# Two recurrences in four spans: 512 steps written out, and the place of the input projection in joint steps

**Profiler page.** The page is one execution under the profiler, slowest core; times in us unless marked ns, Lnnn a source line. Parts: engine busy times, 40 slices in busy tenths (PEclk is TensorE's granted clock), DMA queues, the critical chain, the costliest instruction groups (busy, mean ns, idle before and its releaser), DMA issues. The chain is left out here.

```text
span 11605.0 us, 623960 instructions
## 1 busy us (share of the span) xinstructions
PE 10536.0 (91%) x285961; PEld 8358.6 (72%) x285967; DVE 4723.3 (41%) x19229; ACT 2404.3 (21%) x10971; POOL 313.6 (3%) x739
## 2 busy tenths in 40 slices
PE   6777789999999889999999889999999889999999
PEld 3444438888888648888888558888888457777776
DVE  2222224444444324444444334444444233333333
ACT  1111102222222102222222112222222111111111
POOL 0000000000000000000000000000000000000000
PEclk9999999999999999999999999999999989999999
DMA  2000160000000250000000330000000520000000
GB/s 83 24 31 25 72 250 5 5 5 5 5 5 5 102 208 5 5 5 5 5 5 5 157 154 5 5 5 5 5 5 5 205 110 6 6 6 6 8 6 13
DMA packets 67625, 455.74 MB, mean 39 GB/s; under 512 B 8833, under 2 KB 8833, under 8 KB 39778
## 3 DMA queue, kind: packets, MB, share of 16 engines
q1 hardware_dynamic: 50658, 381.17, 8.4%
q10 hardware_dynamic: 9216, 16.78, 0.4%
q0 software_dynamic: 5120, 16.78, 0.4%
HBM read 364.30 MB, written 50.40 MB: 36 GB/s over the span
## 5 line engine op out<-in xcount | busy, mean ns | idle before, releaser
L119 PE MATMUL bank<-weights,h_gru 128*2 128x128 f32 x131072 | 4145.3, 277 | 307.4 <-issue 261.3
L119 PEld LDWEIGHTS bank<-weights,h_gru 128*2 128x2 f32 x131072 | 3502.0, 112 | 720.4 <-issue 337.3
L119 PE MATMUL bank<-weights,h_leaky 128*2 128x128 f32 (+1 forms) x65536 | 2278.0, 277 | 341.2 <-ACT h_leaky L613 265.8
L119 PEld LDWEIGHTS bank<-weights,h_leaky 128*2 128x2 f32 (+1 forms) x65536 | 1799.7, 98 | 698.1 <-ACT h_leaky L613 555.5
L119 PE MATMUL bank<-weights,rh_run 128*2 128x128 f32 (+1 forms) x65536 | 2263.6, 278 | 29.9 <-issue 4.9
L119 PEld LDWEIGHTS bank<-weights,rh_run 128*2 128x2 f32 (+1 forms) x65536 | 1657.0, 98 | 579.6 <-DVE rh_run L701 524.3
L699 DVE STREAM_TRANSPOSE r_t_run<-bank 128x128 f32<-128x128 f32 x2048 | 649.2, 317 | 1250.8 <-PE bank L119 1241.5
L728 DVE STREAM_TRANSPOSE l_t_run<-bank 128x128 f32<-128x128 f32 x2048 | 649.0, 317 | 773.6 <-PE bank L119 659.7
L720 DVE STREAM_TRANSPOSE h_t_run<-bank 128x128 f32<-128x128 f32 x2048 | 649.1, 317 | 667.7 <-PE bank L119 655.2
L608 ACT ACTIVATE l_gate_and_h_run<-l_t_run 128x8 f32<-128x8 f32 x2048 | 444.4, 217 | 1943.3 <-DVE l_t_run L728 1943.3
L703 DVE STREAM_TRANSPOSE z_t_run<-bank 128x128 f32<-128x128 f32 x2048 | 649.1, 317 | 396.9 <-PE bank L119 192.2
(11 more groups left out here) (159 smaller groups left out, 4283.3 us busy)
## 6 DMA issues: line engine op xcount, KB each, us to landing
weights<-in_w_key SPq DMA_DIRECT2D x64, 2048.0 KB, 8.2
weights<-in_w_value SPq DMA_DIRECT2D x64, 2048.0 KB, 13.0
ada_w_run<-in_w SPq DMA_DIRECT2D x16, 1024.0 KB
xin_run<-expert_in SPq DMA_DIRECT2D x64, 256.0 KB, 12.9
expert_out<-yo_run ACTq DMA_DIRECT2D x64, 256.0 KB, 10.1
weights<-in_wg SPq DMA_DIRECT2D x12, 1024.0 KB, 14.8
weights<-in_ug SPq DMA_DIRECT2D x12, 1024.0 KB, 21.9
acts<-in_x SPq DMA_DIRECT2D x8, 1024.0 KB, 19.8
```

The source lines that it names most:

```text
L119: last = pe.matmul(bank[32 * j:32 * j + m, 0:P], states[:, q, :], w[:, q, j * P:(j + 1) * P], start=False, stop=(q == KC - 1), tile_positi ...
```

**Starting point.**

| what | value |
|---|---|
| time, median of 3 runs | 11572.88 us (11572.09 to 11589.41) |
| the profiled execution's own time | 11606.82 us |
| its span in the profile | 11605.0 us |
| PE busy (matmul) | 10536.0 us, 91% of the span |
| DVE busy | 4723.3 us, 41% |
| ACT busy | 2404.3 us, 21% |
| instructions executed | 623960 |
| mean granted clock of PE | 0.967 |

**Computes.**

```python
def leaky_step(h, z_t):                                   # layer 0
    gate = sigmoid(h @ Wh.T + z_t @ Wz.T + b)
    return tanh(h * (1.0 - alpha) + gate * z_t)

def gru_step(h, xzt, xrt, xht):                           # layer 2; x.t = seq @ W. for all positions
    z = sigmoid(xzt + h @ U_z + vz)
    r = sigmoid(xrt + h @ U_r + vr)
    hh = tanh(xht + (r * h) @ U + vh)
    return (1.0 - z) * h + z * hh

x = x + leaky(x); x = x + experts(x); x = x + gru(x); x = x + adapted(x)   # out = einsum('btc,bco->bto', x, layer)
```

**Patch.** In `recurrences` the loops of PE, ACT and DVE over 16 iterations become Python loops, so that all 512 steps are written out and every semaphore is waited for with a constant; the loops of GpSimd and of the DMA queue stay. In joint calls the projection of the next block moves from the end of the step to between Z and the products with rh. The semaphore of each chain that counted two events per step is split in two, and some waits on DVE change their order. In the GRU-only call one output product stands in every step, in banks 6 and 7 in turn, and the products on zeros there are gone.

```diff
-            with pe.Fori(0, NI) as i:
+            def project_next(i, s, p):
+                g, q = s // KC, s % KC
+                if g in gates:
+                    if s == 0:
+                        pe.wait_ge(xp_g_in, i * 2 + p + 2)
+                    if s == L * KC:
+                        pe.wait_ge(xp_l_in, i * 2 + p + 2)
+                    if q == 0:
+                        pe.wait_ge(const_in[g], i * 2 + p + 2)
+                    project(pe, bank[g][1 - p], w_in[g], inputs(g, 1 - p), q)
+
+            for i in range(NI):
...
+                    if with_l and with_g:
+                        project_next(i, s, p)
                     if with_g:
                         pe.wait_ge(rh_ready, st + 1)
                         matvec(pe, bank[H][p], k.ug[:, H], rh[:, :, 0:B * (s + 1)]).then_inc(h_ps, 1)
...
-                    g, q = s // KC, s % KC
-                    if g in gates:
...
-                        project(pe, bank[g][1 - p], w_in[g], inputs(g, 1 - p), q)
+                    if not (with_l and with_g):
+                        project_next(i, s, p)
...
-                    elif outputs and u % (2 * KC) < KC:
...
+                    elif outputs:
+                        g, n = st // (2 * KC), st % (2 * KC)
+                        if n == 0 and g >= 2:
+                            pe.wait_ge(early_ready, g)
+                        b, q = n // KC, n % KC
+                        last = pe.matmul(k.banks[6 + g % 2][:, b * OT:(b + 1) * OT], k.layer[:, b, q, g % KC * P:(g % KC + 1) * P],
+                                         early_steps(i)[:, :, q, b], start=(n == 0), stop=(q == KC - 1), skip_group_check=True)
...
-            with act.Fori(0, NI) as i:
+            for i in range(NI):
...
-                        act.wait_ge(l_chain, 2 * st + 2)
+                        act.wait_ge(l_summed, st + 1)
...
-            with dve.Fori(0, NI) as i:
+            for i in range(NI):
...
-                        dve.wait_ge(cand, st + 1)
-                        dve.wait_ge(g_chain, st + 1)
                         if s == 0:
                             dve.wait_ge(g_added, i * 2 + p + 1)
+                        dve.wait_ge(g_kept, st + 1)
+                        dve.wait_ge(cand, st + 1)
                         dve.tensor_tensor_scan(pairs_at(k.h_gru, u + 1), times_g[:], add_g[:], 0.0, ALU.mult, ALU.add).then_inc(g_h, 1)
...
+                        dve.wait_ge(l_leaked, st + 1)
                         dve.wait_ge(l_gate, st + 1)
-                        dve.wait_ge(l_chain, 2 * st + 1)
-                        dve.tensor_tensor_scan(up[:], x_ring[:, p, 2 * S * s:2 * S * s + 2 * S], add_l[:], 0.0, ALU.mult, ALU.add).then_inc(l_chain, 1)
+                        dve.tensor_tensor_scan(up[:], x_ring[:, p, 2 * S * s:2 * S * s + 2 * S], add_l[:], 0.0, ALU.mult, ALU.add).then_inc(l_summed, 1)
```

More of the change, by code:

```diff
@@ L430, in recurrences @@
             add_l, up = (sb(n, [P, 2 * S]) for n in ("l_gate_and_h", "l_update"))
-            xp_l_in, x_ring_in, l_ps, l_pre, l_gate, l_chain, l_h, l_added = (sem("l_" + n) for n in (
-                "xp_in", "x_ring_in", "ps", "pre", "gate", "chain", "h", "added"))
+            xp_l_in, x_ring_in, l_ps, l_pre, l_gate, l_leaked, l_summed, l_h, l_added = (sem("l_" + n) for n in (
+                "xp_in", "x_ring_in", "ps", "pre", "gate", "leaked", "summed", "h", "added"))
         if with_g:
@@ L438, in recurrences @@
             rh = sb("rh", [P, KC, G * B])
-            xp_g_in, r_ps, z_ps, h_ps, pre_r, pre_z, pre_h, r_gate, z_gate, cand, rh_ready, g_chain, g_h, g_added = (sem("g_" + n) for n in (
-                "xp_in", "r_ps", "z_ps", "h_ps", "pre_r", "pre_z", "pre_h", "r_gate", "z_gate", "cand", "rh_ready", "chain", "h", "added"))
+            xp_g_in, r_ps, z_ps, h_ps, pre_r, pre_z, pre_h, r_gate, z_gate, cand, rh_ready, g_kept, g_h, g_added = (sem("g_" + n) for n in (
+                "xp_in", "r_ps", "z_ps", "h_ps", "pre_r", "pre_z", "pre_h", "r_gate", "z_gate", "cand", "rh_ready", "kept", "h", "added"))
         warm = sb("warm", [P, D], BF16)
@@ L561, in _ @@
                             last.then_inc(xw_ps, 1)
-                    elif outputs and u % (2 * KC) < KC:
[L564 to L571, removed]
+                    elif outputs:
[5 more added lines that the diff above has]
+                                         early_steps(i)[:, :, q, b], start=(n == 0), stop=(q == KC - 1), skip_group_check=True)
+                        if n == 2 * KC - 1:
                             last.then_inc(early_ps, 1)
@@ L575, in _ @@
                         for _ in range(3):
-                            pe.matmul(k.banks[2 if with_l else 6][0:B, :], warm[:, 0:B], warm[:, :], start=True, stop=True)
+                            pe.matmul(k.banks[2][0:B, :], warm[:, 0:B], warm[:, :], start=True, stop=True)
         @block.scalar
@@ L688, in _, with early_output @@
             dve.wait_ge(ready, 1)
-            with dve.Fori(0, NI) as i:
+            def early_output(g):
+                i, o = g // KC, g % KC
+                if o == 0:
+                    dve.wait_ge(early_stored, 16 * i + 16)
+                dve.wait_ge(early_ps, g + 1)
+                dve.scalar_tensor_tensor(o_sb[:].rearrange("p (t c b) -> p b t c", c=KC, b=B)[:, :, :, o],
+                                         early_steps(i)[:, :, o, :].rearrange("p t b -> p b t"), 2.0,
+                                         k.banks[6 + g % 2][:, 0:B * OT].rearrange("p (b t) -> p b t", b=B), ALU.mult, ALU.add).then_inc(early_ready, 1)
+            for i in range(NI):
                 for u in range(U):
@@ L705, in _ @@
                         dve.wait_ge(l_h, st + 1)
-                        dve.tensor_tensor(second(add_l[:]), at(k.h_leaky, before), leak[:], ALU.mult).then_inc(l_chain, 1)
+                        dve.tensor_tensor(second(add_l[:]), at(k.h_leaky, before), leak[:], ALU.mult).then_inc(l_leaked, 1)
                     if with_g:
[L708 to L716, removed]
+                        if outputs and st and st % (2 * KC) == 0:
+                            early_output(st // (2 * KC) - 1)
                         dve.wait_ge(z_gate, st + 1)
-                        dve.scalar_tensor_tensor(second(add_g[:]), second(times_g[:]), 1.0, h, ALU.subtract, ALU.mult, reverse0=True).then_inc(g_chain, 1)
+                        dve.scalar_tensor_tensor(second(add_g[:]), second(times_g[:]), 1.0, h, ALU.subtract, ALU.mult, reverse0=True).then_inc(g_kept, 1)
                         dve.wait_ge(h_ps, st + 1)
                         dve.transpose(th[:], bank[H][p][:, 0:P]).then_inc(pre_h, 1)
-                        dve.wait_ge(cand, st + 1)
-                        dve.wait_ge(g_chain, st + 1)
                         if s == 0:
                             dve.wait_ge(g_added, i * 2 + p + 1)
+                        dve.wait_ge(g_kept, st + 1)
+                        dve.wait_ge(cand, st + 1)
                         dve.tensor_tensor_scan(pairs_at(k.h_gru, u + 1), times_g[:], add_g[:], 0.0, ALU.mult, ALU.add).then_inc(g_h, 1)
@@ L737, in _ @@
                         dve.tensor_tensor(xw[:], k.banks[0][0:B, :], b2[:], ALU.add).then_inc(xw_ready, 1)
+            if outputs:
+                early_output(NI * KC - 1)
     clear_semaphores(nc, sems + with_l * [k.leaky_in] + with_g * [k.gru_in])
```

**Outcome.** New time over old: 0.9637, so faster.

The changed kernel takes 11156.44 us (median of 4 runs, 11151.46 to 11159.19) against 11572.49 us for the kernel before: ratio 0.9637, 95% interval 0.9621 to 0.9654. That is 416 us less where 607 us had been forecast; the time lies above the range. The profiled execution took 11154.14 us.

The account below looks back on a forecast made before the run. Each step was taken as a chain through PE, DVE and ACT with little slack, so PE's instruction stops cost in full. The sum 11573 - 507 - 50 - 50 = 10966 us gave a forecast of 10965 us, range 10840 to 11090.

Parts of the forecast that it names:

- the loop ends: Turns of the 32-step loops in all five spans: 15 x (6.6 + 3 x 8.0 + 3.2) = 507 us, nearly all expected back.
- a quicker hop: Leaky-only span, gate's end to scan's start: 0.1 us saved on each of 512 steps, 50 us.
- the projection's new place: Joint spans: moved into PE's 0.26 us wait for rh, the projection no longer delays R; at most 120 us, taken as 50.
- 8.0 for a joint turn: Joint spans: about 8.0 us lost where the loop turns round, from two ends read at 7.6 and 8.5.
- Constants and the new order should save 0.1 us: Leaky scan, begun 0.13 us after the gate against 0.03 at other hops: 0.1 us on each of 512 steps.
- The mean of 4.00 us over the 3.92 of undisturbed steps: Joint steps: this gap was taken to allow the projection's move at most 120 us.
- The output products: GRU-only span: respreading these products was counted as nothing.
- The strongest way to the other side: Code written out in full starves PE of instructions, ending near 11860 us; slower was given 0.03.
- The 0.35 us per step: Extra time on each of 2560 steps if PE starves of instructions, eating the gain and more.

**Why the prediction was half right.**

The forecast was 10965 us, 607 us less, in three terms: 507 us for the loop ends, 50 for a quicker hop (the time from the end of ACT's gate to the start of DVE's scan) in the leaky step, 50 for the projection's new place. Measured were 416 us less. The main cause is that the change also writes two waits at each scan in the other order, which took back 113 us; the projection's 50 us did not come either.

- **The loop ends: right in mechanism, somewhat high in size.** A loop of 32 steps stopped PE at every turn, in joint spans by 2.98 and 2.10 us, and behind the stops its products ran at a granted clock of 0.50, so that those with rh (r times the state) took 1.94 us instead of 1.06. Written out, no such stop is left and the clock there is 1.00. Taken over all 15 turns of each span, a turn of the kernel before cost 6.5 us in the leaky-only span, 7.2 in the joint ones and 3.2 in the GRU-only one, 470 us together; the forecast had 8.0 for a joint turn, from two of 45. With the loops alone written out, the five spans take 150 + 343 + 49 = 542 us less than before (leaky 1289.3 to 1139.0, joint 6487.6 to 6144.6, GRU 2095.9 to 2046.7); 48 of them are the leaky steps themselves, 2.322 to 2.227 us (medians) on 511. That leaves 494 us for the loops, some 460 of them at the turns and the rest in joint steps between them. The Trainium skill, in "Runtime: NRT & Kernel Launch", section "Instruction fetch mechanics", says that prefetch is sequential and that a taken branch whose target is not in the current window forces a fetch before execution goes on. The trace agrees in that PE's stops of over 1 us in joint steps stood at the loop ends alone and went with the branch; that they are fetches it does not show, its only word for them is "issue".
- **"Constants and the new order should save 0.1 us": the step that failed.** The order of the waits was taken for a gain, and looked at only for the leaky scan. Constants alone do save 0.1 us: with the loops alone written out and the gate's wait still first, the leaky scan's idle time fell from 0.38 to 0.28 us. The new order took 0.07 of that back. The leaky scan saved 0.03 us per step instead of 0.1. The GRU's scan, which had carried the right wait before, lost: its idle time went from 584.7 to 726.2 us over 2048 steps, 0.07 us each on the last link of the step, and no term of the sum had that.
- **What the order cost: the main cause of the shortfall.** With the gate waits written first again and nothing else changed, the spans of the changed kernel shrink by 36 us (leaky), 44 (joint) and 33 (GRU), 113 together, and the kernel took 11032.35 us, which lies in the range of the forecast. With the projection put back as well it took 11005.33 us against 11168.48 on the same chip, 163 us less; that is both edits together. The order has its limit on the path: swapping the waits in the kernel before, with its loops, lengthened the scan's idle time by 158 us and the kernel by only about 46.
- **The projection's 50 us, worth nothing.** The projection computes the inputs of the next block of steps, and the change puts it into PE's wait for rh. That its loads fit there was right: the weight loads for the products with rh start 0.05 us after rh as before. But the end of the joint step was not held by the projection: put back to the end, the joint spans took 6200.4 us against 6198.2, PE merely waiting in the other place. The mean of 4.00 us over the 3.92 of undisturbed steps was taken for a cost of the projection; away from the loop ends the median step was 3.97 us, so 3.92 was that of the quickest steps and not the usual one. With quick scans, steps over their median of 3.97 us remain wherever the projection stands; what makes them is only seen as "issue", 15.1 us in 1900 with the gate waits first, and stays open.
- **What balanced it, by luck.** The output products, one per step in place of two in four of eight, were counted as nothing. With the gate waits first they shorten the GRU-only span from 2047 to 2020 us, 27 us.

By the spans the account closes: 542 us from the loops written out (the constants' part included) and 27 from the output products, less 113 from the order of waits and 9 in the joint spans otherwise, make 447, and the traces of the kernel before and of the changed one differ by 446 there. The other 30 us to the measured 416 lie in the starting point: the trace of the kernel before is of an execution 34 us longer than its median. Why that kernel's time moves so much, no run shows.

The strongest way to the other side, that written-out code starves PE, did not come in the changed kernel: PE's weight loads waited 1.8 us in 1900 for "issue". The 0.35 us per step that the forecast set for it was worked out from no row. For the variants with quick scans it is not ruled out, as their stops of 14 to 21 us in 1900 have no other releaser.

**What to carry to other kernels.**

A loop end on the engine that sets the pace costs what the trace shows around it, the stop and the slow products behind it, times the turns; average over all turns, as two of 45 read 8.0 us here where the mean was 7.2.

**What was not expected of the hardware.**

A scan that carries the last wait itself started about 0.03 us after the engine it waited for had ended, one behind a separate wait 0.10 us after (scan of the GRU: 0.285 and 0.355 us idle per step), and the leaky scan of the kernel before, behind the instruction for its register, 0.13 us after. The kernel before took 11572.49, 11631.78 and 11640.75 us in three sets of runs, 0.6% from end to end, the changed kernel 11156.44 and 11168.48 us in the first and the last of them, only 0.1%.
